# A two-layer graph network on one core: rows of every third ring, and one more tile picked by TensorE

## The chip, the cores and the metric

One core of one Trainium2 chip. The metric is the device time of one execution in microseconds, the median of several runs. The profiled execution of the kernel before is one run of its own, with its own time beside the span that the trace covers.

## The reference

3125 nodes with 128 float32 features `x`; 53125 edges, sorted by destination (25000 random ones in both directions and 3125 loops), each with a source `src`, a destination `dst`, one of 32 types and a weight.

```python
# layer 1: graph convolution with degree norm, batch norm over nodes, residual, layer norm
deg  = segment_sum(1, dst+loop);  dinv = rsqrt(deg)
agg  = segment_sum((x @ W)[src] * dinv[src] * dinv[dst], dst) + b      # loops added once more
y    = relu(agg);  x1 = layernorm(x + gamma*(y - mean(y))*rsqrt(var(y)+eps) + beta)
# layer 2: relational convolution, 8 bases, 32 types, residual, layer norm
coef = w_comp[etype]                                                   # one row of 8 per edge
msg  = sum_b (x1[src] @ weight[b]) * coef[:, b] * edge_weight
out  = layernorm(x1 + relu(segment_sum(msg, dst) + bias))
```

## The kernel before

**Tiles.** The edges lie in `TILES` = 416 tiles of 128, one edge on each partition. As they are sorted by destination, a tile's destinations fall in a window of `WIN` = 12 neighbouring nodes; its sums are a matmul of 12 columns (96 with 8 bases), which VectorE (DVE) then adds at the window's place in a row of sums (L1239 in layer 1, L1443 in layer 2).

**Layer 1** goes in 16 batches of 26 tiles. For 18 tiles of a batch nothing is gathered: DVE makes two one-hots per tile (`one_hots`, L1217 and L1218) from keys that GpSimd (POOL) copies to a stage (`stage_keys`, L519), TensorE (PE) counts with them (L875), ScalarE (ACT) copies the counts out (L712), and PE multiplies them with the nodes' features in three bf16 parts (L884). For the other 8 tiles POOL gathers rows of `xs_dram` by indirect DMAs (`gather0`, L527), one per tile; PE multiplies them with window one-hots (L893). `xs_dram` is written by three DMAs of SyncE (SP; L414 to L419), the last with 53 rows; POOL waits for `s_xsst`, then does `stage_keys(2)`, the gathers of batch 0, `stage_keys(3)`, the gathers of batch 1 and so on. `stage_keys(m)` waits for DVE's one-hots of batch m-2. `stage_tiles` on ACT (L704) writes the indices.

**Layer 2** goes in `RINGS` = 26 rings of 16 tiles. Two tiles of a ring, 7 and 14 (`PICKS`), are not gathered: PE spreads their sources (`sources`, L976), DVE makes a one-hot over all 3125 nodes (`one_hot_of_sources`, L1380), PE picks the rows with 25 matmuls (`pick`, L988) and DVE sums three parts into `G` (`picked_out`, L1389). The rest are gathered by POOL, one indirect DMA per tile (`gather_ring`, L615), in halves: the indices of ring i+1's half come from ACT (`sums_out`, L799) once PE has used ring i's half, as `G` holds one ring. In ring 4, 8, ..., 24 (a gang of `FOUR` rings, six gangs) tile 12 comes as 128 single-row DMAs (`fetch_rows`, L372) in chunks of 4: 19 chunks of a gang by SP, 13 by ACT, all into one buffer `G_rows`; SP's first chunk waits until that buffer has been used. PE multiplies each tile with weights `S` (L1027), ACT copies the sums out (L793), PE puts them through the bases (`through_bases`, L1041: 16 matmuls per ring), DVE adds. The types of each ring's edges are loaded by SP (four DMAs, each to 32 partitions: one group of tiles, repeated over the 32 types; L361, L444) and made one-hots by ACT (L672, L675). The last ring goes in two halves: tiles 0 to 7, through the bases, tiles 8 to 15, through the bases, each followed by DVE's adds. In `PE`, `pick` and `sources` for the next ring stand between the quads of four tiles.

**Order.** Each engine's order is written out by hand; semaphores join them. DMAs of SP and ACT go on one queue each, POOL's gathers on a third.

Of the kernel before, what the change touches and what calls it, by code (L numbers as in the profile page):

```python
# [32 lines left out]
P = 128  # L33
# [3 lines left out]
def gnn_kernel(nc, x, src, dst, etype, eweight, w0, b0, gamma, beta, w1, wcomp, b1, out, xs_dram, x1_dram):  # L37
# [28 lines left out]
    PICKS = (HALF - 1, RING - 2)  # L66
    STEPS = RINGS + 1
    ROW_TILE = 12
    FOUR = 4
    GANGS = (RINGS - 2) // FOUR  # L70
    CHUNK = 4
    ROW_SEMS = 8
    SP_CHUNKS = (7, 6, 6)
# [16 lines left out]
    assert FOUR * GANGS + 2 == RINGS and ROW_TILE // QUAD == NQ - 1 and ROW_TILE not in PICKS  # L90
    assert ACT_CHUNKS == 1 + NQ * (FOUR - 1)
    assert GROUPS * CT == RING and TLAST == 32 and 0 < REST

    with ExitStack() as ctx:
# [283 lines left out]
        def _(sp):  # L378
# [14 lines left out]
            for n, tile in enumerate(PICKS):  # L393
# [25 lines left out]
            sp.dma_start(xs_dram[(HB - 1) * P:N, :], words[0:NTAIL, HB - 1, :]).then_inc(s_xsst, 16)  # L419
# [60 lines left out]
        def _(pool):  # L480
# [40 lines left out]
            def gather0(w, m, b):  # L521
# [3 lines left out]
                for j in range(GB):  # L525
# [981 lines left out]
```

## Time and profile before

| | |
|---|---|
| median of 3 runs | 738.37 us (738.21 to 739.35) |
| profiled execution | 740.69 us, its span 738.9 us, mean granted clock 0.954 |
| busy, share of span | PE 83%, DVE 78%, POOL 69%, ACT 36% |
| layer 1's gathers | 50.96 to 214.37 us |
| layer 2's gathers | 257.82 to 708.86 us |
| HBM traffic over the span | 71 GB/s |

All times in the rows are microseconds from the span's start. POOL's busy time counts 0.95 us for an indirect DMA; the short time between two of them, in which the next is set up, is listed as idle with the releaser "issue". PEclk is the granted TensorE clock: 1.00 is 2.4 GHz, 0.50 is 1.2 GHz.

### The profile page before, as it was taken

What the parts mean: (1) busy time and instruction counts of PE and PEld (TensorE: products, weight loads), DVE (VectorE), ACT (ScalarE), POOL (GpSimd) and SP (SyncE); (2) the same over time, 40 slices, a digit from 0 to 9 for tenths busy, and PEclk for the clock granted to TensorE, in tenths of its full rate; (3) what the DMA queues carried; (4) which work ended last, traced back from release to release, by engine and by line L of the source; (5) the groups of instructions that cost most, each with busy time, mean ns of one, the idle gap of its engine ahead of it and who ended that gap; (6) DMA issues with size and microseconds to landing.
All of it is one profiled execution on the core that took longest, in us unless ns stands there. A gap on an engine that the chain in (4) does not pass through costs nothing.

```text
span 738.9 us, 19793 instructions
## 1 busy us (share of the span) xinstructions
PE 614.7 (83%) x5018; PEld 491.0 (66%) x5018; DVE 578.0 (78%) x1861; ACT 269.4 (36%) x624; POOL 510.2 (69%) x585
## 2 busy tenths in 40 slices
PE   3369999999986269989999998898899899999861
PEld 1238998889874246767777766676667667767661
DVE  7999999999838988778777777777778777777436
ACT  2566777777715751221222221121121121211203
POOL 2037777777788377777777777777777777777742
PEclk9979999999999579999999999999999999999956
DMA  6043232222220222222222222222222222222213
GB/s 169 9 148 82 75 79 75 76 78 77 79 55 0 87 75 67 67 70 67 70 69 69 74 68 77 70 68 66 69 69 69 68 66 68 70 73 64 66 26 87
DMA packets 38478, 52.85 MB, mean 72 GB/s; under 512 B 11593, under 2 KB 26326, under 8 KB 38422
## 3 DMA queue, kind: packets, MB, share of 16 engines
q0 software_dynamic: 17600, 36.08, 18.7%
q1 hardware_dynamic: 17408, 13.84, 6.3%
q10 hardware_dynamic: 3414, 2.36, 1.3%
q14 instruction: 41, 0.34, 0.2%
q8 instruction: 15, 0.25, 0.1%
HBM read 46.63 MB, written 5.60 MB: 71 GB/s over the span
## 4 chain that ended last, share of the span: by engine, by line
POOL 37%; issue 24%; DVE 21%; DMA 7%; PE 6%; DVEq 2%; ACT 1%; ACTq 1%; POOLq 0%; SPq 0%
POOL keys_room L615 34%; DVE keys_room L1218 6%; DMA keys_room<-x_dram,idx 5%; POOL late L527 3%; DVE oh_src L1217 3%; DVE sum L1239 2%; DVE Y L1239 2%; DVE stats L1362 1%; PE misc L988 1%; PE ring_ps L1027 1%; DMA late<-xs_dram,idx 1%; PE ring_ps L930 1%; DVEq L1239 1%; PE z_ps L1041 1%; ACTq L366 1%
## 5 line engine op out<-in xcount | busy, mean ns | idle before, releaser
L615 POOL DMA_INDIRECT keys_room<-x_dram,idx x358 | 340.5, 951 | 114.5 <-issue 108.2
L988 PE MATMUL misc<-Xparts,sum 128*128 128x384 bf16 x1300 | 229.1, 327 | 6.9 <-DVE keys_room L1389 6.8
L1380 DVE TENSOR_TENSOR sum<-misc,node_id 128x3200 bf16<-128x3200 f32 x53 | 184.7, 3485 | 11.7 <-PE misc L976 11.4
L988 PEld LDWEIGHTS misc<-Xparts,sum 128*128 128x128 bf16 x1300 | 127.7, 100 | 82.1 <-DVE keys_room L1389 9.7
L793 ACT COPY late<-ring_ps 128x384 f32<-128x384 f32 x104 | 49.8, 479 | 294.8 <-PE ring_ps L1027 294.8
L884 PE MATMUL z_ps<-room,Xparts 128*128 128x216 bf16 x1200 | 151.3, 256 | 0.0
L1027 PE MATMUL ring_ps<-room,keys_room 128*128 128x96 f32 x820 | 124.0, 282 | 32.7 <-DMA keys_room<-x_dram,idx 32.3
L527 POOL DMA_INDIRECT late<-xs_dram,idx x128 | 123.6, 966 | 37.6 <-issue 34.6
L1027 PEld LDWEIGHTS ring_ps<-room,keys_room 128*128 128x128 f32 x820 | 111.3, 193 | 48.6 <-DMA keys_room<-x_dram,idx 43.5
L712 ACT CAST room<-ring_ps 128x300 bf16<-128x300 f32 x288 | 114.0, 412 | 35.7 <-PE ring_ps L875 21.3
L884 PEld LDWEIGHTS z_ps<-room,Xparts 128*128 128x128 bf16 x1200 | 112.0, 97 | 8.8 <-issue 0.2
L1443 DVE TENSOR_TENSOR late<-late,z_ps 128x12 f32 x416 | 69.5, 167 | 60.7 <-PE z_ps L1041 9.4
L1218 DVE TENSOR_SCALAR keys_room<-iota_keys,stage 128x300 bf16<-128x300 f16 x288 | 98.5, 344 | 0.0
L875 PE MATMUL ring_ps<-keys_room,oh_src 128*128 128x300 bf16 x288 | 81.6, 301 | 6.9 <-DVE keys_room L1218 6.5
L1041 PE MATMUL z_ps<-late,W 128*128 128x192 f32 (+1 forms) x432 | 77.6, 335 | 1.8 <-DVE late L1443 1.2
L1217 DVE TENSOR_SCALAR oh_src<-iota_wrap,stage 128x128 bf16<-128x128 f16 x288 | 70.7, 245 | 9.2 <-PE ring_ps L875 9.1
L1041 PEld LDWEIGHTS z_ps<-late,W 128*128 128x128 f32 x432 | 70.4, 197 | 2.3 <-DVE late L1443 1.4
L1413 DVE TENSOR_TENSOR room<-ohw,z_ps 128x768 f32<-128x768 bf16 x52 | 49.4, 952 | 19.3 <-PE ring_ps L1027 18.0
L1389 DVE TENSOR_REDUCE keys_room<-misc 128x128 f32<-128x384 f32 x52 | 28.8, 554 | 28.4 <-PE misc L988 25.9
L672 ACT ACTIVATE apart<-types,rel_id 128x512 bf16<-128x512 int32 x27 | 19.5, 721 | 53.6 <-issue 50.0
L875 PEld LDWEIGHTS ring_ps<-keys_room,oh_src 128*128 128x128 bf16 x288 | 27.4, 99 | 12.0 <-issue 7.0
L893 PE MATMUL misc<-ohw,late 128*128 128x12 bf16 x384 | 28.5, 169 | 6.7 <-DMA late<-xs_dram,idx 6.6
(187 smaller groups left out, 453.6 us busy)
## 6 DMA issues: line engine op xcount, KB each, us to landing
G_rows<-x_dram SPq DMA_DIRECT2D x456, 0.5 KB
types<-in_edge_type_dram SPq DMA_DIRECT2D x111, 64.0 KB
keys_room<-x_dram,idx POOLq DMA_INDIRECT x358, 2.5
G_rows<-x_dram ACTq DMA_DIRECT2D x312, 0.5 KB
late<-xs_dram,idx POOLq DMA_INDIRECT x128
x_dram<-Xs SPq DMA_DIRECT2D x6, 256.0 KB
out_dram<-Y SPq DMA_DIRECT2D x12, 128.0 KB
xs_dram<-Xparts SPq DMA_DIRECT2D x1, 1248.0 KB
```

The lines of the kernel that those rows point to most:

```text
L527: g.indirect_dma_start(G0w[:, q, :], None, xs_dram[:, :], bass.IndirectOffsetOnAxis(ap=idx0[:, b, j:j + 1], axis=0)).then_inc(s_g0[q], 16)
L615: g.indirect_dma_start(G[:, q, :], None, x1_dram[:, :], bass.IndirectOffsetOnAxis(ap=idx[:, b, j:j + 1], axis=0)).then_inc(s_g[q], 16)
L712: a.copy(counts[:, b, :, j * WIN:(j + 1) * WIN], ring_ps[(b * BATCH + j) % 4][:, 0:KEYS].rearrange("p (h j) -> p h j", j=WIN)).then_inc(s_ ...
L875: t.matmul(ring_ps[(b * BATCH + j) % 4][:, 0:KEYS], oh_src[:, b * BATCH + j, :], oh_key[:, b * BATCH + j, :], start=True, stop=True).then_ ...
L884: last = t.matmul(z_ps[b][:, 0:BW], Xp[q % 3][:, q // 3, :], counts[:, b, q // 3, :], start=(q == 0), stop=(q == 3 * HB - 1))
L988: last = t.matmul(misc[0][:, 0:3 * D], oh_pick[:, n, h, :], Xparts[:, h, :, :].rearrange("p c f -> p (c f)"), start=(h == 0), stop=(h == H ...
L1027: t.matmul(ring_ps[q][:, at:at + K * WIN], source, S[:, j, :, :].rearrange("p k j -> p (k j)"), start=True, stop=True).then_inc(s_mm, 1)
L1041: last = t.matmul(z_ps[bank][:, cols], W1[:, k, :], by_basis[:, k, cols], start=(k == 0), stop=(k == K - 1))
L1217: v.tensor_scalar(oh_src[:, q, :], iota_row[:, :], stage0[:, b, 1, j:j + 1], None, ALU.is_equal)
L1218: v.tensor_scalar(oh_key[:, q, :], iota_keys[:, :], stage0[:, b, 0, j:j + 1], None, ALU.is_equal).then_inc(s_oh, 1)
L1380: v.tensor_tensor(oh_pick[:, n, :, :], misc[1][:, n * P:(n + 1) * P].unsqueeze(1).to_broadcast([P, HB, P]), node_id[:, :].unsqueeze(2).to_ ...
L1443: v.tensor_tensor(sum1[:, bass.ds(at[n], WIN)], sum1[:, bass.ds(at[n], WIN)], z_ps[bank][:, j * WIN:(j + 1) * WIN], ALU.add).then_inc(s_ad ...
```

## The change

- **Rings.** A gang has 3 rings instead of 4, so 8 gangs; tile 12 of ring 3, 6, ..., 24 comes as rows. `G_rows` has two buffers; the loops of SP, ACT and PE take two gangs per turn. SP issues 6, 6 and 5 chunks in the three rings of a gang, ACT 15: one ahead of each ring's `sums_out` and one after each quad.
- **Types.** Three groups of a ring's types go in one DMA to 96 partitions, the fourth in a second, instead of four.
- **Layer 1.** POOL issues the first 4 gathers of batch 0 before `stage_keys(2)`. The last store to `xs_dram` is split in 48 and 5 rows.
- **Last ring.** Tile 13 is not gathered; PE picks it with 25 further matmuls between the tiles of the first half and their bases, from a one-hot that DVE makes ahead of ring 24's adds, and DVE reduces it after these adds.

The diff without asserts, semaphore names, the setup of the picked tile's indices and lines that only carry a new count:

```diff
+    EXTRA = 13
...
-    FOUR = 4
-    GANGS = (RINGS - 2) // FOUR
+    GANG = 3
+    GANGS = (RINGS - 2) // GANG
...
-    ROW_SEMS = 8
-    SP_CHUNKS = (7, 6, 6)
+    ROW_SEMS = 4
+    SP_CHUNKS = (6, 6, 5)
...
-picks_i = sb("picks_i", [RINGS + 1, 2, P], I32)
-picks_hl = sb("picks_hl", [RINGS + 1, 2, 2, P], I32)
+picks_i = sb("picks_i", [RINGS + 2, 2, P], I32)
+picks_hl = sb("picks_hl", [RINGS + 2, 2, 2, P], I32)
...
-G_rows = sb("G_rows", [P, D], F32)
+G_rows = [sb(f"G_rows{i}", [P, D], F32) for i in range(2)]
...
-    for g in range(GROUPS):
-        e0 = (i * RING + g * CT) * P
-        n = min(CT * P, E - e0)
-        eng.dma_start(types[g * R:(g + 1) * R, 0:n],
-                      etype[e0:e0 + n].partition_broadcast(R)).then_inc(s_types, 16)
...
-def fetch_rows(eng, engine_type, g, c):
+    full = GROUPS - 1
+    first, last = i * RING * P, (i * RING + full * CT) * P
+    n = CT * P if not isinstance(i, int) else min(CT * P, E - last)
+    eng.dma_start(types[0:full * R, :],
+                  etype[bass.ds(first, full * CT * P)].rearrange("(g x) -> g x", g=full)
+                  .unsqueeze(1).to_broadcast([full, R, CT * P])).then_inc(s_types, 16)
+    eng.dma_start(types[full * R:GROUPS * R, 0:n],
+                  etype[bass.ds(last, n)].partition_broadcast(R)).then_inc(s_types, 16)
...
+def fetch_rows(eng, engine_type, g, buf, c):
...
-    sp.dma_start(xs_dram[(HB - 1) * P:N, :], words[0:NTAIL, HB - 1, :]).then_inc(s_xsst, 16)
+    for r0, r1 in ((0, NTAIL // 16 * 16), (NTAIL // 16 * 16, NTAIL)):
+        sp.dma_start(xs_dram[(HB - 1) * P + r0:(HB - 1) * P + r1, :], words[r0:r1, HB - 1, :]).then_inc(s_xsst, 16)
...
-        if isinstance(i, int):
-            load_types(sp, i % RINGS)
-        else:
-            for g in range(GROUPS):
-                sp.dma_start(types[g * R:(g + 1) * R, :],
-                             etype[bass.ds(i * (RING * P) + g * CT * P, CT * P)].partition_broadcast(R)
-                             ).then_inc(s_types, 16)
...
-    def gang_of_rings(w, g):
...
-        next_types(w, g * FOUR + 3)
+        load_types(sp, i % RINGS if isinstance(i, int) else i)
...
+    def gang_of_rings(w, g, buf):
...
-            next_types(w, g * FOUR + (4 + part))
+            next_types(w, g * GANG + (3 + part))
...
-                sp.wait_ge(s_mm, w * TILES + g * (FOUR * RING) + (RING + ROW_TILE + 1))
+                sp.wait_ge(s_mm, w * TILES + g * (GANG * RING) + 1)
...
-                fetch_rows(sp, mybir.EngineType.SP, g, c)
+                fetch_rows(sp, mybir.EngineType.SP, g, buf, c)
...
-        with sp.Fori(0, GANGS - 1) as g:
-            gang_of_rings(w, g)
-        gang_of_rings(w, GANGS - 1)
+        with sp.Fori(0, GANGS // 2 - 1) as two:
+            for buf in range(2):
+                gang_of_rings(w, two * 2 + buf, buf)
+        for buf in range(2):
+            gang_of_rings(w, GANGS - 2 + buf, buf)
...
-    sp.wait_ge(s_types, n_pass * (RINGS * 16 * GROUPS) + 2 * 16 * GROUPS)
+    sp.wait_ge(s_types, n_pass * (RINGS * 32) + 2 * 32)
...
-        pool.wait_ge(s_xsst, 48)
+        pool.wait_ge(s_xsst, 64)
...
-        with pool.Fori(0, NB // 2 - 1) as i:
+        gather0(w, 0, 0, range(GB // 2))
+        stage_keys(w, 2, 0)
+        gather0(w, 0, 0, range(GB // 2, GB))
+        stage_keys(w, 3, 1)
+        gather0(w, 1, 1)
+        with pool.Fori(0, NB // 2 - 2) as i:
...
-                stage_keys(w, i * 2 + (2 + b), b)
-                gather0(w, i * 2 + b, b)
+                stage_keys(w, i * 2 + (4 + b), b)
+                gather0(w, i * 2 + (2 + b), b)
...
-            for u in range(FOUR):
-                gather_ring(w, gang * FOUR + (u + 1), ROW_TILE if u == FOUR - 1 else RING)
-        gather_ring(w, RINGS - 1, RING)
+            for u in range(GANG):
+                gather_ring(w, gang * GANG + (u + 1), ROW_TILE if u == GANG - 1 else RING)
+        gather_ring(w, RINGS - 1, EXTRA)
...
-            if gang is not None and (u > 0 or q == NQ - 1):
-                c = sum(SP_CHUNKS) + (0 if u == 0 else 1 + (u - 1) * NQ + q)
-                fetch_rows(act, mybir.EngineType.Activation, gang, c)
+            if gang is not None:
+                row_chunk(gang, buf, u * (NQ + 1) + 1 + q)
...
-        with act.Fori(0, GANGS) as g:
-            for u in range(FOUR):
-                type_one_hots(w * RINGS + g * FOUR + (u + 2))
-                sums_out(w, g * FOUR + u, g, u)
+        with act.Fori(0, GANGS // 2) as two:
+            for buf in range(2):
+                g = two * 2 + buf
+                for u in range(GANG):
+                    type_one_hots(w * RINGS + g * GANG + (u + 2))
+                    if u == 0:
+                        act.wait_ge(s_mm, w * TILES + g * (GANG * RING) + 1)
+                        act.sem_inc(s_turn)
+                    row_chunk(g, buf, u * (NQ + 1))
+                    sums_out(w, g * GANG + u, g, buf, u)
...
-    def sources(i, oh_done):
+    def sources(i, oh_done, extra=False):
...
+        for part in range(2) if extra else ():
+            t.matmul(misc[1][:, 2 * P:3 * P], unit[:, RINGS + 1:RINGS + 2].to_broadcast([P, P]),
+                     picks[:, part, 0, :], start=(part == 0), stop=(part == 1))
...
+                elif j == EXTRA and last_ring:
+                    pe.wait_ge(s_extraout, w + 1)
+                elif j == EXTRA:
+                    pe.wait_ge(s_g[j], (w * (RINGS - 1) + i) * 16 + 16)
...
-                        pe.wait_ge(s_rows[c], (w * GANGS + gang) * PER_GANG + PER_GANG)
-                    source = G_rows[:, :]
+                        pe.wait_ge(s_rows[buf][c], (w * (GANGS // 2) + gang) * PER_GANG + PER_GANG)
+                    source = G_rows[buf][:, :]
...
-                    sources(i + 2, (w * RINGS + i) * 2 + 6)
+                    sources(i + 2, (w * RINGS + i) * 2 + 6, before_last)
...
-        def gang_of_rings(g, before_last=False):
-            for u in range(FOUR):
-                i = g * FOUR + (u + 1)
-                if u < FOUR - 1:
-                    tiles_of(w, i, whole, beside=True, plain=g * (FOUR - 1) + (u + 1))
+        def gang_of_rings(two, buf, before_last=False):
+            g = two * 2 + buf
+            for u in range(GANG):
+                i = g * GANG + (u + 1)
+                if u < GANG - 1:
+                    tiles_of(w, i, whole, beside=True, plain=g * (GANG - 1) + (u + 1))
...
-                    tiles_of(w, i, whole, beside=True, gang=g)
-                if u < FOUR - 1 or not before_last:
+                    tiles_of(w, i, whole, beside=True, gang=two, buf=buf, before_last=before_last)
+                if u < GANG - 1 or not before_last:
...
-        with pe.Fori(0, GANGS - 1) as g:
-            gang_of_rings(g)
-        gang_of_rings(GANGS - 1, before_last=True)
+        with pe.Fori(0, GANGS // 2 - 1) as two:
+            for buf in range(2):
+                gang_of_rings(two, buf)
+        for buf in range(2):
+            gang_of_rings(GANGS // 2 - 1, buf, before_last=(buf == 1))
...
+        pe.wait_ge(s_ohextra, w + 1)
+        for h in range(HB):
+            last = t.matmul(misc[0][:, 0:3 * D], oh_pick[:, 1, h, :],
+                            Xparts[:, h, :, :].rearrange("p c f -> p (c f)"),
+                            start=(h == 0), stop=(h == HB - 1))
+        last.then_inc(s_extra, 1)
...
-        tiles_of(w, RINGS - 1, second, plain=PLAIN - 1)
+        tiles_of(w, RINGS - 1, second, plain=PLAIN - 1, last_ring=True)
...
+        v.tensor_tensor(oh_pick[:, 1, :, :],
+                        misc[1][:, 2 * P:3 * P].unsqueeze(1).to_broadcast([P, HB, P]),
+                        node_id[:, :].unsqueeze(2).to_broadcast([P, HB, P]),
+                        ALU.is_equal).then_inc(s_ohextra, 1)
...
+        dve.wait_ge(s_extra, w + 1)
+        dve.wait_ge(s_mm, w * TILES + (RINGS - 2) * RING + (RING + EXTRA + 1))
+        v.tensor_reduce(G[:, EXTRA, :], misc[0][:, 0:3 * D].rearrange("p (c f) -> p f c", c=3),
+                        AX_X, ALU.add).then_inc(s_extraout, 1)
```

## Rows read from the trace of the kernel before

**Rows 1.** The page's chain that ended last: shares of the span by line.

```profile
POOL keys_room L615 34%; DVE keys_room L1218 6%; DMA keys_room<-x_dram,idx 5%; POOL late L527 3%; DVE oh_src L1217 3%; DVE sum L1239 2%; DVE Y L1239 2%; DVE stats L1362 1%; PE misc L988 1%; PE ring_ps L1027 1%; DMA late<-xs_dram,idx 1%; PE ring_ps L930 1%; DVEq L1239 1%; PE z_ps L1041 1%; ACTq L366 1%
```

**Rows 2.** Page, costliest groups: xcount | busy, mean ns | idle before.

```profile
L615 POOL DMA_INDIRECT keys_room<-x_dram,idx x358 | 340.5, 951 | 114.5 <-issue 108.2
L527 POOL DMA_INDIRECT late<-xs_dram,idx x128 | 123.6, 966 | 37.6 <-issue 34.6
L1380 DVE TENSOR_TENSOR sum<-misc,node_id 128x3200 bf16<-128x3200 f32 x53 | 184.7, 3485 | 11.7 <-PE misc L976 11.4
```

**Rows 3.** Timeline of POOL, layer 1: start, us, instruction [idle before <-releaser].

```profile
49.99 0.22 POOL L519 COPY stage<-tables 128x36 f32 x1 [6.86 <-DVE keys_room L1218]
50.96 1.19 POOL L527 DMA_INDIRECT late<-xs_dram,idx  x1 [0.74 <-issue]
...
61.03 0.22 POOL L519 COPY stage<-tables 128x36 f32 x1
```

**Rows 4.** Windows: us, busy PE, PEld, DVE, ACT, POOL; clock, DMA, GB/s.

```profile
46.00:47.00 1.00, 0.84 (x4) 0.38 (x4) 1.00 (x7) 0.87 (x4) 0.00 (x0) 0.50 0.11 33
...
256.00:257.00 1.00, 0.00 (x0) 0.00 (x0) 1.00 (x2) 1.00 (x1) 0.00 (x0) 0.50 0.04 10
```

**Rows 5.** Timeline of POOL, first gather of layer 2.

```profile
257.82 1.94 POOL L615 DMA_INDIRECT keys_room<-x_dram,idx  x1 [3.95 <-issue]
```

**Rows 6.** L1218, 43-57.4 us: min/median/max ns, first, last start.

```profile
L1218 DVE TENSOR_SCALAR keys_room<-iota_keys,stage x38: 280/285/491, 43.1 to 57.3; 128x300 bf16<-128x300 f16 x38
```

**Rows 7.** Waits, whole run: waiter <- releaser: us, times, longest.

```profile
PEld misc L893 <- DMA late<-xs_dram,idx: 10.8, 17, 1.8
...
PEld ring_ps L1027 <- DMA keys_room<-x_dram,idx: 43.5, 65, 1.3
```

**Rows 8.** Timeline of ACT, first idx copy for batch 2 of layer 1.

```profile
63.31 0.20 ACT L704 COPY idx<-src_i 128x8 int32 x1
```

**Rows 9.** Timeline of POOL in layer 2.

```profile
277.67 0.94 POOL L615 DMA_INDIRECT keys_room<-x_dram,idx  x1 [0.30 <-issue]
...
296.83 0.94 POOL L615 DMA_INDIRECT keys_room<-x_dram,idx  x1 [1.96 <-ACT idx L799]
...
383.11 0.94 POOL L615 DMA_INDIRECT keys_room<-x_dram,idx  x1 [0.30 <-issue]
...
707.92 0.94 POOL L615 DMA_INDIRECT keys_room<-x_dram,idx  x1 [0.30 <-issue]
```

**Rows 10.** Timeline of ACT with its DMA queue in layer 2.

```profile
270.85 0.72 ACT L675 ACTIVATE oh_type<-apart,ones 128x512 bf16<-128x512 bf16 x1 [0.25 <-PE z_ps L1004]
...
293.74 1.60 ACTq L372 DMA_DIRECT2D G_rows<-x_dram  x4
...
377.22 0.20 ACT L799 COPY idx<-src_i 128x8 int32 x1
```

**Rows 11.** Timeline of SP's DMA queue in layer 2.

```profile
309.07 13.09 SPq L372 DMA_DIRECT2D G_rows<-x_dram  x24
```

**Rows 12.** Timeline of PE: picks early in layer 2.

```profile
264.82 5.64 PE L988 MATMUL misc<-Xparts,sum 128*128 128x384 bf16 x25
...
272.66 4.23 PE L988 MATMUL misc<-Xparts,sum 128*128 128x384 bf16 x25
```

**Rows 13.** Timeline of PE at the end of layer 2.

```profile
698.57 1.25 PE L1027 MATMUL ring_ps<-room,keys_room 128*128 128x96 f32 x10
...
701.65 0.69 PE L1027 MATMUL ring_ps<-room,keys_room 128*128 128x96 f32 x4 [0.73 <-DMA keys_room<-x_dram,idx]
703.56 2.78 PE L1041 MATMUL z_ps<-late,W 128*128 128x96 f32 x16 [1.22 <-DVE late L1443]
...
712.72 3.73 PE L1041 MATMUL z_ps<-late,W 128*128 128x96 f32 x16 [0.57 <-ACT late L793]
```

**Rows 14.** Timeline of DVE at the end of layer 2.

```profile
698.86 4.64 DVE L1443 TENSOR_TENSOR late<-late,z_ps 128x12 f32 x16 [2.05 <-PE z_ps L1041]
```

**Rows 15.** By windows, columns as rows 4.

```profile
704.00:705.00 1.00, 1.00 (x10) 1.00 (x9) 1.00 (x1) 0.00 (x0) 0.82 (x1) 0.82 0.25 66
```

More of the change, by code:

```diff
@@ L89, in gnn_kernel @@
     assert NB * SPAN == TILES and NB % 2 == 0
-    assert FOUR * GANGS + 2 == RINGS and ROW_TILE // QUAD == NQ - 1 and ROW_TILE not in PICKS
-    assert ACT_CHUNKS == 1 + NQ * (FOUR - 1)
+    assert GANG * GANGS + 2 == RINGS and ROW_TILE // QUAD == NQ - 1 and ROW_TILE not in PICKS
+    assert ACT_CHUNKS == (NQ + 1) * GANG and GANGS % 4 == 0
+    assert HALF < EXTRA < PICKS[1] and EXTRA != ROW_TILE
     assert GROUPS * CT == RING and TLAST == 32 and 0 < REST
@@ L320, in gnn_kernel @@
         s_tail = sem("s_tail")
+        s_ohextra = sem("s_ohextra")
+        s_extra = sem("s_extra")
+        s_extraout = sem("s_extraout")
         s_lrows = sem("s_lrows")
-        s_rows = [sem(f"s_rows{c}") for c in range(ROW_SEMS)]
+        s_rows = [[sem(f"s_rows{i}_{c}") for c in range(ROW_SEMS)] for i in range(2)]
         s_two = sem("s_two")
@@ L371, in fetch_rows @@
                 p = c * CHUNK + j
-                eng.dma_start(G_rows[p:p + 1, :], x1_dram[bass.ds(loaded[j], 1), :]).then_inc(s_rows[c % ROW_SEMS], 16)
+                eng.dma_start(G_rows[buf][p:p + 1, :], x1_dram[bass.ds(loaded[j], 1), :]).then_inc(s_rows[buf][c % ROW_SEMS], 16)
         block = ctx.enter_context(nc.Block())
@@ L401, in _ @@
                              ).then_inc(s_lpick, 16)
-            e0 = (FOUR * RING + ROW_TILE) * P
-            last = e0 + (GANGS - 1) * FOUR * stride
+                e0 = ((RINGS - 1) * RING + EXTRA) * P
+                sp.dma_start(picks_i[RINGS + 1:RINGS + 2, n, :], src[e0:e0 + P].rearrange("(r x) -> r x", r=1)
+                             ).then_inc(s_lpick, 16)
+            e0 = (GANG * RING + ROW_TILE) * P
+            last = e0 + (GANGS - 1) * GANG * stride
             sp.dma_start(rows_i[:, 0:GANGS - 1, :],
-                         src[e0:last].rearrange("(o r x) -> o r x", o=1, x=FOUR * stride)[:, :, 0:P]).then_inc(s_lrows, 16)
+                         src[e0:last].rearrange("(o r x) -> o r x", o=1, x=GANG * stride)[:, :, 0:P]).then_inc(s_lrows, 16)
             sp.dma_start(rows_i[:, GANGS - 1:GANGS, :],
@@ L519, in stage_keys, with gather0 @@
                 g.tensor_copy(stage0[:, b, :, :], keylo[:, :, bass.ds(m * SPAN, BATCH)]).then_inc(s_stage0, 1)
-            def gather0(w, m, b):
+            def gather0(w, m, b, tiles=range(GB)):
                 pool.wait_ge(s_stagei, w * NB + m + 1)
                 pool.sem_inc(s_turn)
-                for j in range(GB):
+                for j in tiles:
                     q = b * GB + j
@@ L668, in type_one_hots @@
             def type_one_hots(n):
-                act.wait_ge(s_types, n * (16 * GROUPS) + 16 * GROUPS)
+                act.wait_ge(s_types, n * 32 + 32)
                 act.wait_ge(s_oht, n + 1)
@@ L751, in picks_as_numbers @@
                 a.copy(unit[:, :], ident[:, :])
-                a.copy(picks[0:RINGS + 1, :, :, :], picks_hl[:, :, :, :]).then_inc(s_picks, 1)
+                a.copy(picks[0:RINGS + 2, :, :, :], picks_hl[:, :, :, :]).then_inc(s_picks, 1)
             def normalise(layer, to, made):
@@ L776, in _ @@
             act.wait_ge(s_x1b, HB // 2)
-            act.wait_ge(s_xsst, 48)
+            act.wait_ge(s_xsst, 64)
             for part in range(2):
@@ L785, in _, with row_chunk, sums_out @@
             a.activation(sum1[:, :], Xs_all[:, :], ACT.Identity, bias=b1_col[:, :], scale=0.0).then_inc(s_act, 1)
-            def sums_out(w, i, gang=None, u=0):
+            def row_chunk(gang, buf, n):
+                fetch_rows(act, mybir.EngineType.Activation, gang, buf, sum(SP_CHUNKS) + n)
+            def sums_out(w, i, gang=None, buf=0, u=0):
                 for q in range(NQ):
@@ L1006, in coefs, with tiles_of @@
                 last.then_inc(s_cmm, 1)
-            def tiles_of(w, i, quads, beside=False, plain=None, gang=None):
+            def tiles_of(w, i, quads, beside=False, plain=None, gang=None, buf=0, before_last=False,
+                         last_ring=False):
                 for q in quads:
@@ L1328, in _ @@
             v.bn_aggr(bn_mv[:, :], stats[:, 0:QH, :].rearrange("p q s -> p (q s)")).then_inc(s_bn, 1)
-            dve.wait_ge(s_lpick, 16 * 6)
+            dve.wait_ge(s_lpick, 16 * 8)
             for part, bits in enumerate((~(P - 1), P - 1)):
```

## Prediction

> **What bounds the kernel now.** I read the page's chain of waits first: a third of the span is POOL issuing layer 2's gathers, more than any other line [rows 1]. The groups give their pace: 358 gathers take 340.5 us of busy time and 114.5 us of set-up between them; layer 1's 128 take 123.6 + 37.6 [rows 2]. In the timeline layer 2's gathers run from 277.67 (the 15th) to 707.92 (the 358th) with one stop: 1.96 us instead of 0.30 before 296.83 [rows 9]. So (430.25 - 1.66) / 343 = 1.25 us per gather, and POOL sets the pace of layer 2 from end to end. PE keeps up with some room: it stands 43.5 us in all waiting for these gathers, 43.5 / 24 = 1.8 us of a ring's 17.5 [rows 7]. What POOL is freed of there is won as long as PE, ACT and DVE stay within it. Layer 1 is paced by POOL as well: the stage copy of batch 3 starts as its 8th gather ends, without idle [rows 3]. And at the end of layer 2 a short chain of PE and DVE follows the last gather [rows 13, 14].
>
> **Layer 1: four gathers ahead of the keys.** POOL does the stage copy of batch 2 at 49.99, released by DVE's 18th one-hot, and its first gather starts at 50.96 [rows 3]. Changed, that gather waits only for the stores to `xs_dram`. When these land the trace doesn't show; the DMA share shows the last of the traffic: 0.11 in 46 to 47 [rows 4], which fits a remainder on one or two of 16 engines (0.11 x 16 = 1.8; 33 GB/s / 1.8 = 18 GB/s for one). In layer 2 the last store's traffic ends soon after 256 (share 0.04 in that microsecond) and the first gather starts at 257.82, some 1.7 us later [rows 4, 5]. With the same delay behind a tail that ends at 47.1 the gather starts at 48.8, a gain of 2.2. If the split store takes away that tail, the bulk is over near 45, so 46.7. But then another limit stands: `stage_keys(3)`, now at 61.03, waits for the 36th one-hot. The 38th starts at 57.3 and a pair takes some 0.4 us, so the 36th ends at 56.8 and POOL is through at 57.1 [rows 3, 6]. That caps the gain at 61.03 - 57.1 = 3.9. Bounds: 0.3 (the stores land just before 49.99) and 3.9; I take 3.7.
>
> The rule for the split: the Trainium skill (DMA: Bandwidth & Descriptors, "Why a DMA increments its semaphore by 16 and not by 1") says that a copy is spread over the largest number of engines up to 16 that divides the slowest dimension of both sides. By it 53 rows go on one engine, 48 on sixteen; the trace's tail of low share agrees.
>
> Does the gain reach the end of layer 1? PE stands 10.8 us there for gathers [rows 7], which exceeds 3.9, and ACT has the indices of batch 2 ready at 63.5, while their first gather starts at about 61.03 + 10.3 = 71.3, 7.8 us later [rows 3, 8]. So POOL can run 3.7 ahead, and the last gather, and with it all between the layers, comes 3.7 earlier.
>
> **Layer 2: 2 gathers fewer by rows.** Eight row tiles instead of six: 2 x 1.25 = 2.5. What takes them: SP needs 13.09 us for 24 rows [rows 11], 13.1 in a ring with 6 chunks plus the types, less than the 17.1 of an average ring of the new gang ((2 x 17.5 + 16.25) / 3); it had rings of 7 chunks and one without. Behind the rows on SP stand the next types, needed a ring later. SP's first chunk now waits for a tile long done, as there are two buffers. ACT spends 1.6 us for a chunk and some 0.3 to set up [rows 10]; 5 per ring are 9.5, with 3.8 for its copies and one-hots 13.3 of 17.1. The tightest place is ring 0: the one-hots end at 271.57 [rows 10], then come a chunk (to 273.5), a copy, a chunk (276.0), a copy of 0.5 and the index copy, done at 276.8; ring 1's first gather is due at 277.67 [rows 9]. It may slip up to 1 us, but POOL waits 1.66 for PE at 296.83 anyway [rows 9], which absorbs it. Later the margin is large: the indices copied at 377.22 are first used at 383.11 [rows 9, 10]. Cost: 0 to 1, I take 0. PE's room of 1.8 per ring shrinks to about 1.4 and stays positive.
>
> **The types' DMAs.** Two issues instead of four cost less of SP's time; nothing waits for SP there. Where they land matters more, below.
>
> **The last ring.** One gather fewer: the last starts 1.25 earlier, at 706.67, and lands by 710.2 (now 711.4: 712.72 less 0.57 and 0.74 of the last tile's work). PE now ends the first half's tiles at 701.65 + 0.69 = 702.34, waits 1.22 and goes through the bases from 703.56, 2.78 us [rows 13]. Changed: 25 picks, 4.23 us at full clock [rows 12], from 702.34 to 706.6. Their one-hot: DVE is free at 698.86 - 2.05 = 696.8, so 3.49 more [rows 2, 14] end at 700.3; ring 24's adds, 4.64, follow to 704.9, before PE asks for them. Bases to 709.4; eight tiles, 16 instructions at 0.125 (ten took 1.25 [rows 13]), to 711.4; ACT 0.57; bases 2.8, to 714.8. Before it was 712.72 + 3.73 = 716.45, so 1.65 earlier. DVE in between: reduce to 707.2, a one-hot for the next pass to 710.7, adds of the first half to 713.0, all before 714.8. This hangs on the clock. It was 1.00 until 704, 0.82 in 704 to 705 [rows 15] and then 0.50, after PE had worked in pieces between waits since 699.8; now it works dense from 702.3. Full clock: -1.65. If it falls at 704.6 all the same and stays: 2.2 us of the picks' 4.23 are done, the rest takes 4.1, to 708.7; bases at 3.73, to 712.4; tiles 4.0, to 716.4; then 0.57 + 3.73, to 720.7, which is 4.3 later. If it falls and comes back, as 25 picks from the low level took 5.64 [rows 12], 1.4 more than 4.23: -0.3. I take -1.65. Two more matmuls in ring 24 (0.3 us) lie beside waits for gathers.
>
> **Sum.** 3.7 + 2.5 + 1.65 = 7.85 off the profiled execution's 740.69 gives 732.8. That execution is 2.3 over the median of 738.37, so the median after is 730.5.
>
> **Rivals.**
> 1. *The tail at half clock*: 3.7 + 2.5 - 4.3 = 1.9 off, 736.5. For it: the clock did fall there. Against: dense work fills the gap.
> 2. *The stores land late*: layer 1 gives 2.2 or even 0.3: 732.0 or 733.9. For it: no row shows the landing. Against: the share falls to 0.11 already before 47.
> 3. *The other side: slow types.* If the three groups' 192 KB go on a few engines, each of these is held for long. With three, 64 KB at the 18 GB/s above are 3.6 us in every ring, in which gathers have to share these engines. A late gather alone costs little: PE falls back once by the lateness and then finds its tiles landed; POOL's index margin of 5.7 covers that. It becomes slower only where POOL itself is held: with x us per ring the price is 25x, so x = 0.31 eats the 7.85, and 1 us gives 730.5 + 25 = 755.5. For it: nothing in the old trace has such a transfer. Against: POOL's set-up stays at 0.30 in the rows of layer 2 whatever else moves beside it.
> 4. *It does nothing*: PE rather than POOL turns out to set the pace of rings and of layer 1 (its room is 10 per cent), 738.4.
>
> The rule behind the third: by the same section of the Trainium skill the slowest dimension of the types' source is 3, and so this DMA would use three engines. No run here shows it yet. The sum stands without it.
>
> **Chances.** The forecast with its neighbours (728.8 to 731.6) 50%; rival 1 12%; rival 2 14%; rival 3 12%; rival 4 6%; a little better than forecast 6%. So faster by over 0.2% (1.5 us, about what a measurement of this kernel tells from no change) 82%, within it 6%, slower 12%. The range takes in rivals 1 and 2: 728.6 to 736.6.
>
> **What would show it.** Layer 1's first gather near 47 instead of 50.96, and `stage_keys(3)` near 57.2. Gathers of layer 2: 355, still 1.25 apart, without stops beyond the one near ring 2. PE's waits for gathers 0.4 us per ring shorter. The clock at 1.00 through the extra picks, 25 of them in about 4.2 us, and the last bases in 2.8. A wrong prediction would show as idle time before POOL's gathers released by ACT's index copies, as a set-up above 0.30 where types are in flight, or as picks of 0.33 us each at the end.

## The result, and the profile after

The changed kernel took 732.84 us (median of 6 runs, 729.05 to 734.99) beside 738.75 for the kernel before on the same chip (6 runs, 738.04 to 739.35): a ratio of 0.992, 95% interval 0.990 to 0.994. The forecast was 730.5 with a range of 728.6 to 736.6. The profiled execution was the slowest of the six: 734.99 us, span 733.2, mean granted clock 0.95. Its stages:

| us | before | changed |
|---|---|---|
| first gather of layer 1 | 50.96 | 45.76 |
| stage copy of batch 3 | 61.03 | 56.56 |
| last gather of layer 1 starts | 213.42 | 208.59 |
| first gather of layer 2 | 257.82 | 250.99 |
| last gather of layer 2 starts | 707.92 | 702.80 |
| from there to the end | 31.0 | 30.4 |

So 4.8 us are won in layer 1 and 2.0 more between the layers. Of these 6.8 only 5.1 are left at the last gather, though layer 2 has three gathers fewer (3.75 us). Some 5.5 us are lost inside layer 2. The page's chain by line and its costliest groups (columns as rows 2):

```profile
POOL keys_room L627 31%; DVE keys_room L1256 6%; PE misc L1012 4%; DMA keys_room<-x_dram,idx 4%; DVE oh_src L1255 3%; POOL late L534 3%; DVE sum L1277 2%; PE ring_ps L1056 2%; DVE Y L1277 2%; DVE stats L1400 1%; DVEq L1277 1%; PE z_ps L1070 1%; PE z_ps L905 1%; PE misc L1119 1%; ACTq L380 1%
...
L627 POOL DMA_INDIRECT keys_room<-x_dram,idx x355 | 338.6, 954 | 118.1 <-issue 108.7
...
L534 POOL DMA_INDIRECT late<-xs_dram,idx x128 | 123.0, 961 | 40.0 <-issue 37.5
```

Against [rows 1] POOL's share fell from 34% to 31%, and PE's picks (L1012) stand with 4% in a chain that held 1% of them. Against [rows 2] three gathers are gone but the idle time before them grew from 114.5 to 118.1. POOL's timeline shows where (start, us, instruction, idle before and its releaser; answers to [rows 3, 5, 9]):

```profile
45.76 1.17 POOL L534 DMA_INDIRECT late<-xs_dram,idx  x1 [2.87 <-issue]
...
50.84 0.22 POOL L526 COPY stage<-tables 128x36 f32<-128x36 f32 x1
...
56.56 0.28 POOL L526 COPY stage<-tables 128x36 f32<-128x36 f32 x1 [0.48 <-DVE keys_room L1256]
...
208.59 0.94 POOL L534 DMA_INDIRECT late<-xs_dram,idx  x1 [0.30 <-issue]
...
250.99 1.92 POOL L627 DMA_INDIRECT keys_room<-x_dram,idx  x1 [3.96 <-issue]
...
269.57 0.94 POOL L627 DMA_INDIRECT keys_room<-x_dram,idx  x1 [0.30 <-issue]
272.28 0.94 POOL L627 DMA_INDIRECT keys_room<-x_dram,idx  x1 [1.77 <-ACT idx L815]
...
293.35 0.94 POOL L627 DMA_INDIRECT keys_room<-x_dram,idx  x1 [3.87 <-ACT idx L815]
...
378.94 0.95 POOL L627 DMA_INDIRECT keys_room<-x_dram,idx  x1 [0.79 <-ACT idx L815]
```

Before, POOL stopped once for ACT's indices, 1.96 us. Now it stops at the first gather of ring 1 (1.77) and, longer, at the first of ring 2 (3.87). Three rows, of the chain of waits, ACT and PE, lead up to that:

```profile
269.57 4.29 DMA keys_room<-x_dram,idx
...
264.45 0.72 ACT L684 ACTIVATE apart<-types,rel_id 128x512 bf16<-128x512 int32 x1 [5.05 <-DMA types<-in_edge_type_dram]
...
274.20 5.91 PE L1012 MATMUL misc<-Xparts,sum 128*128 128x384 bf16 x25
```

The gather issued at 269.57 released PE 4.29 us later; the types of ring 2 held ACT for 5.05; and 25 picks took 5.91 us, where 4.23 is their time at full clock [rows 12]. By windows (columns as rows 4):

```profile
272.00:274.00 2.00, 1.24 (x7) 0.92 (x7) 2.00 (x1) 0.48 (x1) 1.41 (x2) 1.00 0.08 16
274.00:276.00 2.00, 2.00 (x9) 1.11 (x10) 1.59 (x4) 0.12 (x1) 1.42 (x2) 0.66 0.21 53
276.00:278.00 2.00, 2.00 (x8) 0.99 (x7) 0.00 (x0) 0.46 (x2) 1.66 (x2) 0.50 0.28 65
```

PE was busy 1.24 of 2 us, waiting for gathers; then its granted clock went from 2.4 GHz (1.00) to 1.2 GHz (0.50) just as the picks began. From 269.57 on the chain of waits runs through this gather and these picks to ACT's index copy at 292.34 and the gather at 293.35, so both delays reach POOL one to one.

### The profile page after: what moved, and what is told of

It is laid out like the page before. It is cut to its first block, busy times and chain, and to the rows that moved or that the text cites. A ratio compares the mean times of both kernels' runs of the same rounds, so it can differ in the third digit from the quotient of the medians.

```text
span 733.2 us, 20615 instructions
## 1 busy us (share of the span) xinstructions
PE 616.9 (84%) x5045; PEld 492.7 (67%) x5045; DVE 578.9 (79%) x1863; ACT 269.6 (37%) x624; POOL 507.7 (69%) x582
## 4 chain that ended last, share of the span: by engine, by line
POOL 34%; DVE 23%; issue 22%; PE 10%; DMA 5%; DVEq 2%; ACT 1%; ACTq 1%; POOLq 0%; SPq 0%
POOL keys_room L627 31%; DVE keys_room L1256 6%; PE misc L1012 4%; DMA keys_room<-x_dram,idx 4%; DVE oh_src L1255 3%; POOL late L534 3%; DVE sum L1277 2%; PE ring_ps L1056 2%; DVE Y L1277 2%; DVE stats L1400 1%; DVEq L1277 1%; PE z_ps L1070 1%; PE z_ps L905 1%; PE misc L1119 1%; ACTq L380 1%
## 5 line engine op out<-in xcount | busy, mean ns | idle before, releaser
L627 POOL DMA_INDIRECT keys_room<-x_dram,idx x355 | 338.6, 954 | 118.1 <-issue 108.7
L1012 PE MATMUL misc<-Xparts,sum 128*128 128x384 bf16 x1300 | 236.6, 335 | 7.0 <-DVE keys_room L1427 6.9
L1012 PEld LDWEIGHTS misc<-Xparts,sum 128*128 128x128 bf16 x1300 | 130.2, 102 | 86.8 <-DVE keys_room L1427 9.7
L1056 PE MATMUL ring_ps<-room,keys_room 128*128 128x96 f32 x816 | 118.5, 279 | 29.4 <-DMA keys_room<-x_dram,idx 29.0
L1056 PEld LDWEIGHTS ring_ps<-room,keys_room 128*128 128x128 f32 x816 | 108.9, 193 | 42.2 <-DMA keys_room<-x_dram,idx 36.0
L724 ACT CAST room<-ring_ps 128x300 bf16<-128x300 f32 x288 | 114.6, 412 | 35.1 <-PE ring_ps L896 23.2
L1256 DVE TENSOR_SCALAR keys_room<-iota_keys,stage 128x300 bf16<-128x300 f16 x288 | 96.6, 337 | 0.0
L1255 DVE TENSOR_SCALAR oh_src<-iota_wrap,stage 128x128 bf16<-128x128 f16 x288 | 74.6, 259 | 8.5 <-PE ring_ps L896 8.5
L1070 PE MATMUL z_ps<-late,W 128*128 128x192 f32 (+1 forms) x432 | 75.0, 327 | 0.6 <-ACT late L809 0.6
L1070 PEld LDWEIGHTS z_ps<-late,W 128*128 128x128 f32 x432 | 68.2, 190 | 0.9 <-ACT late L809 0.7
L1451 DVE TENSOR_TENSOR room<-ohw,z_ps 128x768 f32<-128x768 bf16 x52 | 49.3, 950 | 20.5 <-PE ring_ps L1056 12.9
```

Of the source, the lines that this page charges most:

```text
L627: g.indirect_dma_start(G[:, q, :], None, x1_dram[:, :], bass.IndirectOffsetOnAxis(ap=idx[:, b, j:j + 1], axis=0)).then_inc(s_g[q], 16)
L724: a.copy(counts[:, b, :, j * WIN:(j + 1) * WIN], ring_ps[(b * BATCH + j) % 4][:, 0:KEYS].rearrange("p (h j) -> p h j", j=WIN)).then_inc(s_ ...
L1012: last = t.matmul(misc[0][:, 0:3 * D], oh_pick[:, n, h, :], Xparts[:, h, :, :].rearrange("p c f -> p (c f)"), start=(h == 0), stop=(h == H ...
L1056: t.matmul(ring_ps[q][:, at:at + K * WIN], source, S[:, j, :, :].rearrange("p k j -> p (k j)"), start=True, stop=True).then_inc(s_mm, 1)
L1070: last = t.matmul(z_ps[bank][:, cols], W1[:, k, :], by_basis[:, k, cols], start=(k == 0), stop=(k == K - 1))
L1255: v.tensor_scalar(oh_src[:, q, :], iota_row[:, :], stage0[:, b, 1, j:j + 1], None, ALU.is_equal)
```

## The experiments

Theory: the three gathers and layer 1 give what was forecast or more, and the types' DMA to 96 partitions takes a large part back (rival 3), by late landings rather than by POOL's set-up. Rival theories: the extra pick or the rows are what disappoints, or the spread of 6 us hides a luckier kernel. Differences from the kernel before are between medians on one chip.

**The changed kernel again, and its types in four DMAs.** The second kernel has the old form of the types' load and all else of the change (the cut leaves out the arguments that stay):

```diff
-    eng.dma_start(types[0:full * R, :], ...)      # 96 partitions
-    eng.dma_start(types[full * R:GROUPS * R, 0:n], ...)
+    for g in range(GROUPS):
+        eng.dma_start(types[g * R:(g + 1) * R, 0:n], ...partition_broadcast(R))
```

> The changed kernel again, in five rounds beside the others of this call. It took 729.05 to 734.99 us in six runs, while the kernel before stays within 1.3 us. Theory A (types on three engines): the landing of ring 1's and ring 2's types and of the gathers beside them is late early in layer 2, PE falls back, its clock dips, and POOL waits for ACT's index copies at rings 1 and 2: 3 to 4 us of idle above the kernel before's 1.66, in every run. Rival B (the rows that ACT and SP now issue from ring 0 on are what is late). Both expect 729 to 735 here.

> The changed kernel with the types loaded as before, four DMAs to 32 partitions each; all else as changed. Theory A (three engines): ring 2's types land 1.4 us sooner after their first issue (4.4 instead of 5.8 us to ACT's use), ring 0's gathers land in 2.6 us instead of up to 4.2, the clock does not dip, and POOL's idle at rings 1 and 2 falls from 1.8 + 3.9 us to about 0.3 + 2; time 3 to 4 us under the changed kernel, near 729 to 730. Rival B (rows from ring 0 on, and a chunk ahead of ring 0's sums): the stops stay and the time stays within 1 us of the changed kernel.

Measured: 732.51 (729.05 to 734.36; ratio 0.991, 0.988 to 0.993) and 727.27 (726.99 to 729.0; 0.9855, 0.9835 to 0.9875), before 737.92. The merged load costs 5.2 us by the medians, above the 3 to 4 of theory A, and 3.9 by the two ratios. Every run without it (up to 729.0) was faster than every run with it (from 729.05). In the second profile of the changed kernel POOL's stops were 1.60 and 1.93, with two of 0.8 later, so 2.3 us of idle over the kernel before and not 3 to 4, and the clock stayed at 1.00 through the first picks. In the trace with four DMAs (two rows of ACT, one of the chain, two of POOL, one of PE):

```profile
263.27 0.72 ACT L681 ACTIVATE apart<-types,rel_id 128x512 bf16<-128x512 int32 x1 [4.10 <-DMA types<-in_edge_type_dram]
...
269.95 0.20 ACT L812 COPY idx<-src_i 128x8 int32 x1
...
269.34 2.48 DMA keys_room<-x_dram,idx
...
270.95 0.94 POOL L624 DMA_INDIRECT keys_room<-x_dram,idx  x1 [0.67 <-issue]
...
289.63 0.94 POOL L624 DMA_INDIRECT keys_room<-x_dram,idx  x1 [1.51 <-ACT idx L812]
...
272.17 4.23 PE L1009 MATMUL misc<-Xparts,sum 128*128 128x384 bf16 x25
```

The types held ACT 0.95 us less, the gather released PE after 2.48 instead of 4.29, the stops were 0.67 and 1.51, the picks ran at full clock. The rows (tile 12, issued by SP and ACT from ring 0 on) are the same in both kernels, so by themselves they are not what disappoints.

**The change without its extra pick** (tile 13 of the last ring gathered again, its one-hot, picks and reduce gone).

> The changed kernel, but tile 13 of the last ring is gathered again and the third pick, its one-hot and its reduce are gone. Prediction's sum: the edit is worth 1.25 for the gather and some 0.4 for the full clock of the last bases, so this is 1.65 us slower than the changed kernel, and its clock falls to 0.50 before the last tiles. Rival (the pick costs as much as the gather gives): no difference within 0.5 us.

Measured: 733.69 (732.6 to 737.11), ratio 0.9946, 0.9925 to 0.9967. Beside the changed kernel the pick is worth 1.2 us by the medians and 2.8 by the two ratios; with runs that spread over 5 us this doesn't tell 1.2 from the 1.65 forecast or from 2.8. Its clock stood at 0.50 from 696 to 702, as expected. The pick isn't what disappoints.

**The kernel before with the merged types alone.**

> The kernel before with one edit: the types in two DMAs (96 and 32 partitions). Theory A: the stop before ring 2 grows from 1.96 us to 3 or more, time 1 to 3 us over the kernel before. Rival B: two issues instead of four are harmless: within 0.3 us of the kernel before.

Measured: 738.98 (737.15 to 740.84) beside 737.92, ratio 1.0007, 0.9994 to 1.0021. The same load costs the old kernel 1 us by the medians and 0.5 by the ratio, which the runs can't tell from none. POOL's stop in its trace was 1.77; theory A wanted 3 or more there and failed for this kernel. ACT's rows show one difference, first of that kernel, whose layer 2 begins at 257.07, then of the changed one, begun at 250.99:

```profile
270.41 0.72 ACT L669 ACTIVATE apart<-types,rel_id 128x512 bf16<-128x512 int32 x1 [4.94 <-DMA types<-in_edge_type_dram]
...
272.66 0.20 ACT L796 COPY idx<-src_i 128x8 int32 x1
```

```profile
266.04 1.82 ACTq L380 DMA_DIRECT2D G_rows<-x_dram  x4
...
268.90 1.59 ACTq L380 DMA_DIRECT2D G_rows<-x_dram  x4
...
271.28 0.20 ACT L815 COPY idx<-src_i 128x8 int32 x1
```

The types are as late in both. In the old kernel the copy of the indices for ring 1 ends 272.86 - 257.07 = 15.8 us after the first gather, and POOL's gather is due at 277.67 - 257.82 = 19.85 [rows 5, 9]. In the changed kernel two chunks of rows stand between, and it ends at 271.48 - 250.99 = 20.5, too late. In the kernel with four types' DMAs it is 270.15 - 250.73 = 19.4; the forecast had 19.0 (276.8 - 257.82).

The other difference weighs more. These are PE's waits for gathers at the start of layer 2, first in the old kernel with the merged types (257 to 280 us), then in the changed one (250 to 275):

```profile
PEld ring_ps L1024 <- DMA keys_room<-x_dram,idx: 0.2, 1, 0.2
```

```profile
PEld ring_ps L1056 <- DMA keys_room<-x_dram,idx: 2.2, 4, 0.8
```

PE waited 0.7 us in the kernel with four DMAs and 0.8 in the kernel before. It began the first picks for ring 1 21.4 us after the first gather in the old kernel with merged types and in the kernel with four DMAs, and 23.2 us after it in the changed one. So neither the merged load alone nor the rows alone held PE up; both together did. Why they do together is open: no run varies the rows beside the merged load.

**The same bytes in two DMAs over more partitions and a larger slowest dimension**: partition p holds type p / 4 of group p mod 4, so that a DMA goes to 64 partitions with the 16 types outermost; the last ring's types come in more pieces.

```diff
+    for h in range(2):
+        eng.dma_start(types[h * 64:(h + 1) * 64, :],
+                      etype[...].rearrange("(g x) -> g x", g=GROUPS)
+                      .unsqueeze(0).to_broadcast([R // 2, GROUPS, CT * P]))
```

> The changed kernel with the types still in two DMAs per ring (for the last ring more), but laid out as partition = 4 x relation + group, 64 partitions and 128 KB each, with 16 relations as the slowest dimension instead of 3 groups. Theory A (the spread over engines decides): the last gather of ring 0 lands in 2.5 us instead of 4.3, and the time is that with four DMAs, 726.5 to 728. Rival C (what costs is that a DMA is larger, or that there are two): like the changed kernel, 731 to 734.

Measured: 728.51 (727.79 to 730.95) beside 738.88, ratio 0.9869, 0.9848 to 0.989, like the kernel with four, if 0.5 above theory A's range. In its trace the last gather of ring 0 released PE after 2.61 us, and POOL didn't stop before ring 1. So neither the number of DMAs nor the bytes cost, but the form. The Trainium skill (DMA: Bandwidth & Descriptors, "Why a DMA increments its semaphore by 16 and not by 1") gives three engines for the merged load, sixteen for this one and for a DMA to 32 partitions; the three times agree with it, though no trace here counts the engines.

**Layer 1's part alone**: order and split store, then the order, then the split, each in the kernel before.

> The kernel before with the layer 1 part alone: four gathers ahead of the keys, and the last store in 48 and 5 rows. Prediction: 3.7 us off. The changed kernel's trace says 4.8 us at layer 1's last gather, and 2 us more where the clock stays at 1.00 between the layers. Theory A: 5 to 7 us off, 731 to 733. Rival (the clock between the layers has nothing to do with it): 4.5 to 5 off, 733 to 734, with the first gather of layer 2 still 44.4 us behind the last of layer 1.

> The kernel before with the gathers ahead of the keys, but the last store of 53 rows whole. If that store's tail on one engine is what the gathers wait for, the first gather starts near 48.5; if not, near 45.8 as in the changed kernel.

> The kernel before with only the last store split in 48 and 5 rows, keys first as before. The first gather stays at 50.9, as POOL waits for DVE's 18th one-hot, and the time stays at 738; the DMA share of 46 to 48 us is under 0.03.

Measured: both parts 734.27 (733.94 to 734.85), ratio 0.9936, 0.9921 to 0.9951, so 4.6 us. These 4.6 us are what the rival had, but the stretch between the layers was 251.68 - 208.64 = 43.0 us and not its 44.4. The other two were run once each: the order 734.85, the split alone 740.2 (before 738.88), no gain. The first gathers in that order (with the split kernel's stage copy above its gather), and the microsecond of [rows 4] in the order's kernel and the split's:

```profile
46.22 1.26 POOL L528 DMA_INDIRECT late<-xs_dram,idx  x1 [3.08 <-issue]
```

```profile
48.00 1.17 POOL L527 DMA_INDIRECT late<-xs_dram,idx  x1 [5.10 <-issue]
...
46.00:47.00 1.00, 1.00 (x4) 0.29 (x4) 1.00 (x7) 0.87 (x3) 0.00 (x0) 0.50 0.10 34
```

```profile
49.84 0.22 POOL L520 COPY stage<-tables 128x36 f32 x1 [6.86 <-DVE keys_room L1219]
50.80 1.18 POOL L528 DMA_INDIRECT late<-xs_dram,idx  x1 [0.74 <-issue]
...
46.00:47.00 1.00, 1.00 (x4) 0.36 (x4) 1.00 (x7) 0.87 (x4) 0.00 (x0) 0.50 0.03 8
```

The split removes the traffic of 46 to 47 (34 to 8 GB/s) and brings the first gather 1.8 us forward, but only where the order lets POOL use it. At the last gather it is worth 0.5 (209.16 and 208.64), where the forecast's two estimates, 3.7 with it and 2.2 without, had 1.5: `stage_keys(3)` ran at 58.09 without the split and at 56.98 with it, held by the cap.

**Where in layer 2 the merged types cost.** The kernel with four DMAs again, and two kernels that use the 96-partition DMA for rings 0 to 8 only, or for rings 9 to 25 only. In both SP's loop over the first two gangs is written out, and the fourth group comes in three pieces, so that the semaphore's counts are the same.

> The changed kernel with the types in four DMAs of 32 partitions, a second time, as the anchor of the three kernels beside it. If the 5.2 us under the changed kernel are real: 726.5 to 728, ratio 0.985, no clock below 1.00 in the tail before the second half's tiles, first picks of layer 2 in 4.2 us. If the first time was a lucky draw of the spread of 729 to 735 that the changed kernel shows: 729 or more.

> The changed kernel; the types of rings 0 to 8 keep the 96-partition DMA, those of rings 9 to 25 come in four DMAs of 32 partitions (SP's loop over the first pair of gangs is written out in both this kernel and its counterpart). Theory A (the price is paid at the start of layer 2, where the late types of ring 2, the late gathers of ring 0 and the dip of the clock stop POOL): the stops before the gathers of rings 1 and 2 stay, some 3.4 us, only those at 379 and 585 (1.6) and the dip in the tail go; 730 to 731.5. Theory B (each ring pays a little, through bandwidth or the clock): 17 of 26 rings are freed, about 727.3 + 5.2 x 9/26 = 729.1, with the stops spread.

> The counterpart: rings 0 to 8 in four DMAs, rings 9 to 25 with the 96-partition DMA. Theory A: no stop of POOL before rings 1 and 2 beyond the 2 us that the four-DMA kernel has, so 728 to 729 (what is left is 0.8 at 585 and the dip in the tail, up to 1.5). Theory B: 727.3 + 5.2 x 17/26 = 730.7.

Measured beside 739.48: four DMAs 728.71 (727.9 to 730.43; ratio 0.9866, 0.9845 to 0.9886), early 732.82 (729.74 to 734.19; 0.9905, 0.9884 to 0.9926), late 729.77 (729.26 to 731.75; 0.987, 0.9851 to 0.9889). The kernel with four DMAs was 1.4 us slower than on the first chip, and so was the kernel before (1.6). By the medians nine early rings cost 4.1 us and seventeen later ones 1.1 (by the ratios 2.9 and 0.3); equal shares per ring (theory B) would be 1.8 and 3.4. So the early rings pay more, as theory A has it. The gather before POOL's stop, the index copy and the stop, first in the early kernel (with its stop before ring 2 and its extra picks), then in the late one:

```profile
270.34 4.64 DMA keys_room<-x_dram,idx
...
272.51 0.20 ACT L827 COPY idx<-src_i 128x8 int32 x1
...
273.51 0.94 POOL L639 DMA_INDIRECT keys_room<-x_dram,idx  x1 [2.23 <-ACT idx L827]
...
292.79 0.94 POOL L639 DMA_INDIRECT keys_room<-x_dram,idx  x1 [1.93 <-ACT idx L827]
...
696.56 5.77 PE L1131 MATMUL misc<-Xparts,sum 128*128 128x384 bf16 x25
```

```profile
270.23 2.46 DMA keys_room<-x_dram,idx
...
270.86 0.20 ACT L827 COPY idx<-src_i 128x8 int32 x1
...
271.87 0.94 POOL L639 DMA_INDIRECT keys_room<-x_dram,idx  x1 [0.69 <-issue]
```

Not all fits: the early kernel was expected at 730 to 731.5 and came out 1.3 above. Its profile lost the clock in the tail too (0.57 in 696 to 698), which I had put down to the later rings' types.

In the kernel with four DMAs POOL stopped once, before ring 2, as in the kernel before:

```profile
290.29 0.94 POOL L624 DMA_INDIRECT keys_room<-x_dram,idx  x1 [1.87 <-ACT idx L812]
```

The start times of POOL's gathers in the profiles, one execution each, tell where the time lies. The last four kernels of the table differ from the changed one in the types' load alone:

| us | first gather of layer 2 to first of ring 2 | to the last gather | from there to the end |
|---|---|---|---|
| before (358 gathers) | 39.0 | 450.1 | 31.0 |
| before, merged types (358) | 38.9 | 449.9 | 30.7 |
| changed (355) | 42.4 | 451.8 | 30.4 |
| changed again | 40.4 | 448.8 | 30.2 |
| four DMAs, both profiles | 38.9 | 446.2 | 28.5 |
| 64 partitions | 39.0 | 446.4 | 28.5 |
| early | 41.0 | 448.6 | 30.7 |
| late | 38.9 | 447.6 | 30.7 |

Up to ring 2 the early kernel lost 2.1 us, just what its gather landed late (4.64 beside 2.53 in the second profile with four DMAs), at a clock of 1.00. The changed kernel's first profile lost 3.4, of which the gather is 1.8 and the picks at half clock 1.7. So the start of layer 2 is only part of the price. The other part, 1.7 to 2.2 us, lies behind the last gather: there the clock was low during the extra picks in all four profiles that have both merged types and the pick (5.28 to 5.91 us for the picks) and at 1.00 in the three without merged types (4.23). The early kernel's last rings have their types in the old form, so their DMAs can't be the direct cause; what the cause is stays open.

**Four DMAs without the extra pick.**

> Types in four DMAs and tile 13 of the last ring gathered as in the kernel before. My sum for the extra pick: 1.25 for the gather and 0.4 for the clock, 1.65, so 728.9. With 25 picks at 4.2 us and the clock at 1.00 in the four-DMA kernel it may be the 1.25 alone, 728.5. If the pick is worth what it was in the changed kernel (1.2): 728.5 as well. If only the types' clock made the tail short: 727.3 or less.

Measured: 731.51 (731.25 to 732.68; ratio 0.9895, 0.988 to 0.9911), 2.8 us over the kernel with the pick on the same chip by the medians, 2.1 by the ratios, more than any of my numbers. PE at the end, without the pick and with it:

```profile
698.30 2.58 PE L1049 MATMUL ring_ps<-room,keys_room 128*128 128x96 f32 x10
...
704.86 3.73 PE L1063 MATMUL z_ps<-late,W 128*128 128x96 f32 x16 [0.57 <-ACT late L806]
```

```profile
693.18 4.23 PE L1116 MATMUL misc<-Xparts,sum 128*128 128x384 bf16 x25
...
697.25 1.92 PE L1067 MATMUL z_ps<-late,W 128*128 128x96 f32 x16
...
699.00 1.73 PE L1053 MATMUL ring_ps<-room,keys_room 128*128 128x96 f32 x14
...
702.31 2.02 PE L1067 MATMUL z_ps<-late,W 128*128 128x96 f32 x16 [0.57 <-ACT late L806]
```

Without the pick the clock stood at 0.50 from 698 on; with it, at 1.00 up to the last bases. The last bases alone are 3.73 - 2.02 = 1.7, and from the last gather to the end it is 30.7 us without the pick and 28.5 with it. So beyond the gather's 1.25 the pick is worth what the clock gives back behind it. The profiled run without the pick also stopped 0.8 us more for indices in layer 2, which has nothing to do with the pick.

## Why the prediction was right, and where not

The forecast of 730.5 lies 2.3 us under the measured 732.84, which is inside its range. The account was right for layer 1 and the rows, but that the whole came out near is luck: one term was put at nothing and cost about 5 us, and others gave more than was taken for them.

- **Layer 1: right, somewhat low.** 3.7 was taken; the last gather came 4.8 earlier and the part alone gave 4.6. The first gather at 45.76 beat the estimate of 46.7, the order alone gave 48.0 for the estimate of 48.8, and `stage_keys(3)` ran at 56.56, released by DVE's one-hot, the cap of 57.1. At the next stage copy the gain was 3.9 (71.25 before, 67.35 changed), as forecast; the rest came in small steps up to the last gather (a batch took 10.17 us instead of 10.24), which nothing here explains. Not forecast either: the stretch between the layers was 2.0 us shorter. Before, PE had a clock of 0.57 in 216 to 220 us; changed, 1.00 in 212 to 220. In ten of the eleven profiles with layer 1's new order the clock kept 1.00 there and the stretch took 42.3 to 43.0 us; in the other, the second of the changed kernel, it dipped (0.50 in 212 to 214), and the stretch took 44.4, as in the three profiles without the new order (44.4 to 44.7).
- **Rows in layer 2: right.** 2.5 was taken, and the slip's 0 to 1 put at 0. With the types in four DMAs the stops cost 0.37 and 1.21 beyond the 0.30 of set-up in one profile and 0 and 1.57 in the other, beside 1.66 before: the slip was absorbed as forecast. The 355 gathers took 446.2 from the first to the last, beside 450.1 for 358: 3.9 less for three gathers of 1.25. But the margin was thin: a gather starts 0.80 us after the end of the copy it waits for (271.48 to 272.28), so of the forecast's own 19.85 - 19.0 = 0.85 us almost nothing was left.
- **Types: the step that failed.** Rival 3 came true beside the rest, with the wrong price: about 5.2 us by the medians (3.9 by the ratios) where I took 0. The DMA's form was named. What fell is "PE falls back once by the lateness and then finds its tiles landed; POOL's index margin of 5.7 covers that". The 5.7 was read near 380 us; before ring 2 POOL had no margin at all, as it waited 1.66 us there for PE already [rows 9], and so PE's lateness of 2.1 (early kernel) to 3.4 us (changed kernel) became POOL's in full. POOL's set-up did stay 0.30, and "25x" was not the form of the cost either: it isn't paid per ring but at the start of layer 2 and behind the last gather. Nor does the merged load do it alone, as the old kernel with it shows.
- **The last ring: too low, with an error in its sum.** 1.65 was taken; it was 2.8 without the merged types and 1.2 to 2.8 beside them. The case at full clock priced both passes through the bases at 2.78, read from a row at 703.56 in which the clock was already falling [rows 13, 15]; at full clock they took 1.92 and 2.02, so 1.6 less in all. Picks took 5.28 in the changed kernel's profile, with the clock at 0.50 in 698 to 700 and back at 1.00 by 702: the third case of my sum, "falls and comes back". With four DMAs they took 4.23, the first case. (In the second case the rest of the picks is 3.9 us and not 4.1, which changes little.)
- **The sum.** By medians: layer 1 4.6; the pick 2.8; the rows, by difference from the four-DMA kernel's 10.65, 3.3 (2.5 by the trace, see above; never run alone); types -5.2. Together 5.5, and 5.9 was measured. The forecast of 7.85 was near since an unseen cost of 5.2 met gains 2.9 larger than assumed.

Open is why the clock falls in some executions and not in others. In the early kernel's profile PE was busy for 0.63 of the 2 us in 272 to 274 and its clock stayed at 1.00 through the first picks; in the changed kernel's it was busy for 1.24 and the clock fell. Open is also how the merged load reaches the tail.

## What to carry to other kernels

Read the margin of a hand-over at the first turn of a pipeline, not in its steady state: here the indices were 5.7 us ahead near 380 us, but before ring 2 POOL was already waiting for PE, and there every microsecond that PE lost was lost for all. Count a merged DMA by its form and not by how many issues it saves: here it made gathers beside it release PE some 2 us late once row DMAs were in flight too, and the same bytes in two DMAs of another form did not. And try the parts of a combined change one by one: one of four took back half of the 10.7 us that the others brought, and without it the kernel runs in 727.3 us (728.7 on another chip) instead of 732.5.

## What was not expected of the hardware

- With row DMAs in flight, a gather of 128 rows behind a 192 KB DMA to 96 partitions released PE 4.29 to 4.98 us after its start (four profiles), against 2.46 to 2.98 where the types came in 32-partition DMAs. In the old kernel, without row DMAs there, the same 192 KB DMA made PE wait only 0.2 us for gathers.
- PE's granted clock fell behind short waits for gathers in some profiles and not in others, and then halved the speed of dense work for some 4 us: 25 picks in 5.91 and 5.28 us instead of 4.23. With the pick the clock was up, or back up, for the tail behind it; without it, it stood at 0.50. So 25 more matmuls shortened the whole by 2.8 us, of which the gather that they replaced is 1.25.
